# Cutting the MLP products into segments and spreading the scan rounds between them, in a four-layer kernel on one core

### What is the reference?

```python
# layer 0 (RWKV time mix and channel mix), per head of 8 features
def step(s, rkvw):
    r_t, k_t, v_t, w_t = rkvw
    a = k_t[:, :, :, None] * v_t[:, :, None, :]
    out = jnp.einsum('bhk,bhkd->bhd', r_t, u * a + s)
    return (a + w_t[:, :, :, None] * s, out)
_, outs = jax.lax.scan(step, s0, xs)
att = ((a4 - m) * jax.lax.rsqrt(var + EPS)).reshape(b, l, E) * gn_w + gn_b   # norm of each head
x = x + att * g @ Wo.T
xn2 = _ln(x, ln2_w, ln2_b); sx2 = _token_shift(xn2, state[:, i0])
x = x + sigmoid(xr @ ffn_Wr.T) * (square(relu(xk @ ffn_Wk.T)) @ ffn_Wv.T)
# layer 1: cross attention on ctx, 32 heads of 8 with 8 key heads, and a layer norm
# layer 2: x is normed, attends to ctx with 16 heads of 16, and then
hidden = out @ cproj_w + cproj_b + residual
y = layer_norm(hidden, ln2_w, ln2_b)
y = gelu(y @ fc_w + fc_b, approximate=True)        # 256 -> 1024
y = y @ proj_w + proj_b                            # 1024 -> 256
x = hidden + y
# layer 3: x attends to [ctx, x] with 16 heads of 16, rmsnorm, and then
out = gelu(out @ mlp_w1 + mlp_b1) @ mlp_w2 + mlp_b2   # 256 -> 1024 -> 256
return out + residual
```

### What does the change do?

The list is written anew from `x_kv2` on. The four scan rounds, which lay in the second attention and just behind it, now lie from the middle of that attention to the end of `x_proj`, with the pieces of `x_fc` and `x_proj` between them. `y_mean`, `y_var`, `y_gate` and `y_wo`, which lay around `x_fc` and `x_proj`, now lie between the first steps of the third attention, and `y_turn2`, `y_mix_k` and `y_mix_r` later in it. `x_fc` and `x_m1` are cut into four pieces of one PSUM bank each, `x_proj` and `x_m2` into four pieces of a half bank's half contraction each; `y_kv` lies between the first two pieces of `x_m1`. The instructions of the pieces are those of before. The products for repeat and sum are as they were.

```diff
-    "y_proj 1", *steps_of(1, 13, 13), "x_out1", "y_proj 2", "x_kv2", "x_turn3", "y_rep 0", "x_q2", "y_proj 3",
-    *steps_of(2, 0, 1), "y_rep 1", "y_p 0", *steps_of(2, 2, 3), "y_col 0", "y_rep 2", "y_p 1", *steps_of(2, 4, 4),
-    "y_col 1", "y_rep 3", *steps_of(2, 5, 6), "y_p 2", *steps_of(2, 7, 7), "y_bonus", *steps_of(2, 8, 8), "x_half2",
-    "x_out2", "y_p 3", "y_col 2", "y_col 3", "x_turn4", "y_mean", "x_fc", "y_var", "x_proj", "y_gate", "x_kc3",
-    "x_turn5", "y_wo", "x_qkv3", *steps_of(3, 0, 2), "y_turn2", *steps_of(3, 3, 4), "y_mix_k", *steps_of(3, 5, 6),
-    "y_mix_r", *steps_of(3, 7, 11), "x_half3", *steps_of(3, 12, 13), "x_out3", "y_rk", "x_turn6", "y_kv", "x_m1",
-    "x_m2",
+    "y_proj 1", *steps_of(1, 13, 13), "x_out1", "y_proj 2", "x_kv2", "x_turn3", "x_q2", "y_proj 3",
+    *steps_of(2, 0, 3), "y_rep 0", *steps_of(2, 4, 6), "y_p 0", "y_bonus", *steps_of(2, 7, 8), "x_half2",
+    "x_out2", "y_rep 1", "y_col 0", "x_turn4", "x_fc 0", "y_p 1", "x_fc 1", "y_rep 2", "x_fc 2", "y_col 1",
+    "x_fc 3", "y_p 2", "x_proj 0", "y_rep 3", "x_proj 1", "y_col 2", "x_proj 2", "y_p 3", "x_proj 3",
+    "x_kc3", "y_col 3", "x_turn5", "x_qkv3", "y_mean", *steps_of(3, 0, 0), "y_var", *steps_of(3, 1, 2), "y_gate",
+    *steps_of(3, 3, 3), "y_wo", *steps_of(3, 4, 6), "y_turn2", *steps_of(3, 7, 8), "y_mix_k", *steps_of(3, 9, 10),
+    "y_mix_r", *steps_of(3, 11, 11), "x_half3", *steps_of(3, 12, 13), "x_out3", "y_rk", "x_turn6", "x_m1 0",
+    "y_kv", *parts_of("x_m1", 1, 3), *parts_of("x_m2"),
...
-            def hidden(j, name, w):
-                for k in range(MI // MH):
-                    pe.wait_ge(*spare(j, name, k))
-                    for e in range(MH):
...
+            def hidden(j, name, w, k):
+                pe.wait_ge(*spare(j, name, k))
+                for e in range(MH):
+                    m = MH * k + e
+                    ins = columns(bank(name, k)[:, e * T:(e + 1) * T], lambda c: w[:, c, m * P:(m + 1) * P],
+                                  lambda c: xT[:, c])
+                ins.then_inc(fills(name, k), 1)
...
+            def mlp_product(j, name, w, hidden_of, part):
+
+                if part == 0:
+                    pe.wait_ge(*spare(j, name))
+                p, first = part // 2, part % 2 * MI // 2
+                for m in range(first, first + MI // 2):
+                    if p == 0 and m % MH == 0:
+                        pe.wait_ge(*taken(j, hidden_of, m // MH))
+                    ins = pe.matmul(bank(name)[:, p * E:(p + 1) * E], hT[:, m, p * P:(p + 1) * P], w[:, m],
+                                    start=m == 0, stop=m == MI - 1)
+                if part == 3:
+                    ins.then_inc(fills(name), 1)
```

More of the change, by code:

```diff
@@ L75, in steps_of, with parts_of @@
     return [f"x_att{layer} {s}" for s in range(first, last + 1)]
+def parts_of(segment, first=0, last=3):
+    return [f"{segment} {k}" for k in range(first, last + 1)]
 ORDER = [
@@ L141, in psum_plan @@
         "x_half2": [("cproj",)],
-        "x_turn4": [("xn4T",)], "x_fc": [("fc", m) for m in range(MI // MH)], "x_proj": [("proj",)],
+        "x_turn4": [("xn4T",)], **{f"x_fc {m}": [("fc", m)] for m in range(MI // MH)}, "x_proj 0": [("proj",)],
         "x_turn5": [("x5T",)], "x_kc3": [("k3", c) for c in range(C)], "x_qkv3": [("q3",)] + [("v3", p) for p in range(NP)],
-        "x_half3": [("out3",)], "x_turn6": [("xn6T",)], "x_m1": [("m1", m) for m in range(MI // MH)], "x_m2": [("m2",)],
+        "x_half3": [("out3",)], "x_turn6": [("xn6T",)], **{f"x_m1 {m}": [("m1", m)] for m in range(MI // MH)}, "x_m2 0": [("m2",)],
         "y_turn": [("crow",), ("xn1T",)], "y_maa": [("maa",)], **{f"y_x5 {n}": [("x5", m)] for n, (m, _) in enumerate(MIX)},
@@ L160, in psum_plan @@
         else:
-            if kind == "x_m2":
+            if segment == "x_m2 0":
                 turn["x"] += 2
@@ L689, in x_att2, with x_fc @@
                         key_block(2, n + 2, L)
-            def x_fc(j):
+            def x_fc(j, k):
+                if k > 0:
+                    return
                 pool.wait_ge(sig["z_ready_x"], nth(j, "z_ready_x", 3 * NP))
@@ L929, in x_turn4, with hidden, x_fc @@
                 per_chunk(j, ("xn4T",), lambda c: xT[:, c], lambda c: dict(bias=col(2, "ln2_b", c), scale=col(2, "ln2_w", c)))
-            def hidden(j, name, bias):
+            def hidden(j, name, bias, k):
                 table(GELU_TANH)
-                for k in range(MI // MH):
-                    act.wait_ge(*full(j, name, k))
-                    for e in range(MH):
[L936 to L942, removed]
+                act.wait_ge(*full(j, name, k))
+                for e in range(MH):
+                    m = MH * k + e
+                    ins = act.activation(hT[:, m], bank(name, k)[:, e * T:(e + 1) * T], ACT.Gelu_apprx_tanh,
+                                         bias=bias[:, m:m + 1])
+                ins.then_inc(drains(name, k), 1)
+            def x_fc(j, k):
+                hidden(j, "fc", fc_b, k)
             def x_turn5(j):
@@ L960, in x_turn6, with x_m1 @@
                 per_chunk(j, ("xn6T",), lambda c: xT[:, c], lambda c: dict(scale=col(3, "postnorm_w", c)))
-            def x_m1(j):
-                hidden(j, "m1", m1_b)
+            def x_m1(j, k):
+                hidden(j, "m1", m1_b, k)
             run(act, {"y_norm": y_norm, "y_wo": y_wo, "x_out1": x_out1, "x_out2": x_out2, "x_out3": x_out3, "y_turn": y_turn, "y_maa": y_maa, "y_proj": y_proj, "y_rep": y_rep, "y_mean": y_mean,
@@ L1343, in x_proj, with x_fc @@
-            def x_proj(j):
-                mlp_product(j, "proj", proj_w, "fc")
+            def hidden(j, name, w, k):
+                pe.wait_ge(*spare(j, name, k))
+                for e in range(MH):
+                    m = MH * k + e
+                    ins = columns(bank(name, k)[:, e * T:(e + 1) * T], lambda c: w[:, c, m * P:(m + 1) * P],
+                                  lambda c: xT[:, c])
+                ins.then_inc(fills(name, k), 1)
+            def x_fc(j, k):
+                if k == 0:
+                    pe.wait_ge(*taken(j, "xn4T"))
+                hidden(j, "fc", fc_w, k)
@@ L1347, in x_turn5, with x_proj @@
+            def x_proj(j, part):
+                mlp_product(j, "proj", proj_w, "fc", part)
             def x_turn5(j):
@@ L1404, in x_turn6, with x_m1, x_m2 @@
                 turn(j, "xn6T", z_tok)
[L1406 to L1411, removed]
+            def x_m1(j, k):
+                if k == 0:
+                    pe.wait_ge(*taken(j, "xn6T"))
+                hidden(j, "m1", m1_w, k)
+            def x_m2(j, part):
+                mlp_product(j, "m2", m2_w, "m1", part)
             run(pe, {"y_turn": y_turn, "y_maa": y_maa, "y_x5": y_x5, "y_proj": y_proj, "y_bonus": y_bonus, "y_rep": y_rep,
@@ L1648, in x_out2, with x_proj @@
                 norm(j, b_tok, z_tok, "x", 3, EPS5)
-            def x_proj(j):
-                add_product(j, "proj", b_tok, 3)
+            def x_proj(j, part):
+                if part == 3:
+                    add_product(j, "proj", b_tok, 3)
             def x_qkv3(j):
@@ L1670, in x_out3, with x_m2 @@
                 norm(j, c_tok, z_tok, "x", 4, EPS6, rms=True)
-            def x_m2(j):
-                add_product(j, "m2", b_tok, 5)
+            def x_m2(j, part):
+                if part == 3:
+                    add_product(j, "m2", b_tok, 5)
             run(dve, {"y_norm": y_norm, "y_shift": y_shift, "y_x5": y_x5, "y_proj": y_proj, "y_bonus": y_bonus,
```

### What does the profiler show before the change?

How to read it: one execution, slowest core, us unless ns; L and a number is a source line. 1 busy time by engine, 2 the same in 40 slices (tenths; PEclk the granted TensorE clock), 3 DMA queues, 4 the chain that set the end, 5 groups by cost and what they waited for, 6 DMA issues and landing times.

```text
span 2698.2 us, 44296 instructions
## 1 busy us (share of the span) xinstructions
PE 2402.1 (89%) x15363; PEld 1656.6 (61%) x15363; DVE 1345.8 (50%) x2579; ACT 1191.0 (44%) x2428; POOL 837.5 (31%) x659
## 2 busy tenths in 40 slices
PE   4698998989989899998999989898998999989878
PEld 3466665665667566675666657666675666657645
DVE  1564454546545464454645545464454645545443
ACT  2244544435444444444444444444444444444343
POOL 4242241323313332142422423233132422423222
PEclk8899999999999999999999999999999999999999
DMA  6000000000000000000000000000000000000000
GB/s 172 13 5 5 17 5 17 1 5 17 5 17 1 13 9 5 17 5 13 5 5 17 5 17 1 13 9 5 17 5 13 5 5 17 5 17 1 5 1 5
DMA packets 82349, 34.75 MB, mean 13 GB/s; under 512 B 61668, under 2 KB 81416, under 8 KB 82184
## 3 DMA queue, kind: packets, MB, share of 16 engines
q1 hardware_dynamic: 80564, 30.85, 4.5%
q10 hardware_dynamic: 1620, 1.27, 0.2%
HBM read 27.91 MB, written 4.19 MB: 12 GB/s over the span
## 4 chain that ended last, share of the span: by engine, by line
PE 48%; issue 27%; DVE 17%; ACT 4%; POOL 4%; DVEq 0%; POOLq 0%; ACTq 0%
PE bank L1001 18%; PE bank L1339 5%; DVE mx L1601 4%; PE bank L1260 3%; PE bank L1054 3%; DVE scan L1540 3%; PE bank L1222 3%; DVE probs L1605 3%; PE bank L1149 2%; PE bank L1372 2%; PE bank L1104 2%; DVE scan L1533 2%; PE bank L1282 2%; POOL b_tok L631 1%; DVE sx L1480 1%
## 5 line engine op out<-in xcount | busy, mean ns | idle before, releaser
L671 POOL TENSOR_TENSOR arena<-arena,head 128x512 f32<-128x512 f32 (+1 forms) x224 | 351.9, 1597 | 666.3 <-ACT arena L746 372.2
L867 ACT ACTIVATE probs<-probs 128x512 f32<-128x512 f32 x320 | 201.4, 629 | 358.4 <-DVE probs L1605 358.4
L1601 DVE TENSOR_REDUCE mx<-bank 128x8 f32<-128x512 f32 (+1 forms) x320 | 219.3, 685 | 135.3 <-PE bank L1222 81.5
L1149 PEld LDWEIGHTS bank<-ident,probs 128*128 128x128 f32 x1280 | 144.4, 141 | 196.2 <-issue 103.1
L746 ACT ACTIVATE probsT<-bank 128x512 f32<-128x512 f32 x320 | 189.0, 591 | 166.7 <-PE bank L1149 165.5
L1605 DVE TENSOR_TENSOR probs<-bank,mx 128x512 f32<-128x512 f32 x320 | 221.2, 691 | 19.1
L1592 DVE TENSOR_TENSOR b_tok<-bank,b_tok 128x512 f32<-128x512 f32 x64 | 44.2, 691 | 372.6 <-PE bank L1339 278.1
L1149 PE MATMUL bank<-ident,probs 128*128 128x128 f32 x1280 | 203.5, 282 | 24.0 <-DVE o_tok L1620 23.9
L646 POOL TENSOR_TENSOR scan<-scan,rT 128x512 f32<-128x512 f32 x128 | 188.9, 1495 | 111.3 <-DVE scan L1540 111.3
L1260 PE MATMUL bank<-arena,qT 128*64 128x512 f32 x768 | 207.1, 618 | 0.0
L1540 DVE TENSOR_TENSOR_SCAN scan<-decay,scan 128x520 f32<-128x520 f32 x128 | 183.7, 1474 | 0.0
(11 more groups left out here) (224 smaller groups left out, 4542.1 us busy)
## 6 DMA issues: line engine op xcount, KB each, us to landing
Kaug<-in_mask_Bx1xSxS_ff SPq DMA_DIRECT2D x64, 128.0 KB, 2.7
x_tok<-in_x SPq DMA_DIRECT2D x16, 256.0 KB, 2.7
ctx_tok<-in_ctx SPq DMA_DIRECT2D x16, 256.0 KB, 2.7
out<-b_tok SPq DMA_DIRECT2D x16, 256.0 KB, 2.2
m_w<-in_L_xattn_mlp_w SPq DMA_DIRECT2D x2, 1024.0 KB
fc_w<-in_L_xattn_fc_w SPq DMA_DIRECT2D x1, 1024.0 KB
proj_w<-in_L_xattn_proj_w SPq DMA_DIRECT2D x1, 1024.0 KB
crow<-in_ctx SPq DMA_DIRECT2D x32, 4.0 KB
```

The costliest lines, as they stand in the source:

```text
L671: pool.tensor_tensor(dst, src[:, None, :].to_broadcast([P, CH, n_keys]), head16[:, :, None].to_broadcast([P, CH, n_keys]), ALU.mult)\
L867: act.activation(slot, slot, ACT.Exp).then_inc(sig[f"exp{layer}"], 1)
L1149: ins = pe.transpose(bank("T", layer, n)[:, m * P:(m + 1) * P], probs[n % 3][:, m * P:(m + 1) * P], ident[:])
L1601: dve.tensor_reduce(top, scores, AX, ALU.max).then_inc(sig["vector_step_x"], own_x.one())
```

### How long did it take before?

| | |
|---|---|
| time, median of 3 | 2704.75 us (2703.71 to 2713.35) |
| profiled execution | 2700.05 us, its span 2698.2 us, mean granted clock 0.978 |
| busy, share of the span | TensorE matmul 89%, VectorE 50%, ScalarE 44%, GpSimd 31% |
| one tile, 938.00 to 1099.06 us | 161.06 us, TensorE busy 147.20 us, clock 0.98 |
| one matmul of fc or m1, proj or m2 (mean) | 384 ns, 379 ns |
| VectorE's maximum and subtraction of a score tile (mean) | 685 ns and 691 ns |
| ScalarE's exponential of a score tile (mean) | 629 ns |

### What did the forecast say?

TensorE was taken to bound the kernel at about 161 us per group of four sequences. Gains of 4.6 us against costs of 8.1 left 3.5 us per tile, times 15 to 16: 54 us slower, 2756 us, range 2705 to 2800.

### Faster or slower?

New time over old: 1.0843, so slower.

The changed kernel takes 2935.56 us (median of 4, 2930.3 to 2938.99) against 2705.2 us before: ratio 1.0843, 95% interval 1.0816 to 1.0871. It is slower by 230 us. The forecast was slower by 51 us.

A forecast was written before the change was run, and what follows sets the result against it.

The forecast's parts named there:

- the three transposes: x_turn3, x_turn4, x_turn5: TensorE waits for an evacuation of two halves behind each, costing 1.2, 0.8 net and 0.8 us per tile.
- The bare first steps of the second attention: Start of the second attention: its bare first steps add 0.4 us per tile.
- The kv product: Behind the first piece of m1 its wait shrinks to that for xn6T: minus 0.4 us per tile.
- Its first gap: Third attention: 5.2 us of group norm chain and score tile 1 against about 3 us of TensorE work, 2.3 idle.
- two dips of the clock: At the third layer norm's cproj stretch and the kv product: clock perhaps holds, gaining 1.3 and 1.65 us per tile.
- the one long gap: Third attention, behind the group norm chain's gap: slower clock costs 1.5 us more per tile.
- The strongest case for the other side: Softmax steps: small products cost nothing, both clock dips vanish, 2.5 us per tile won, 2665 us; faster had chance 0.20.

### Why the direction was right and the size was wrong

**The main cause.** The change took the chain of layer 0's group norm (mean product, square, variance product, logarithm, exponential, multiplication, scale, gate, output product) out of its cover. Before, the fc product, 7 us of TensorE work that needs nothing from that chain, stood between its two products, and the proj product, another 7 us, behind the second. Afterwards it stood between the first softmax steps of the third attention, where the engines are tied to each other step by step. Each engine works through its list in order, so VectorE and ScalarE stood still with softmax work at hand and TensorE ran dry. Moving the norm and what follows it alone, with everything else as before, made the kernel take 2897.6 us in place of 2704.9: 192.7 of the 230 us lost. With only VectorE's multiplication of the chain set behind two score tiles, the changed kernel took 2875.4 us, 60 less. Setting the whole chain directly ahead of the attention gave back 39 of the 230 us; there its tail, a layer norm on VectorE, still held up the first softmax step, and TensorE waited 3.7 us for it in 13 of 15 tiles. So the move is the cause; how much of it is the lost cover and how much the softmax steps as neighbours stays open.

**Half of the loss is clock.** TensorE is busy for 124 us more with the same instructions and idle for 110 us more. When it was kept busy through the gaps with repeats that change nothing, the kernel became 86 us faster (2849.6 us) with the clock at 0.978 on average, as in the kernel before. The repeats could only add work, so the clock costs at least these 86 us.

**Two thirds of the idle time were forecast.** The forecast's waits add up to 4.9 us per tile more idle, and the trace has 7.2. One by one: 1.2, 0.8 net and 0.8 us for the three transposes that nothing stands behind any more, so that TensorE waits for their evacuation; measured were waits of 1.35, 1.19 (where the mean product had waited 0.44 before) and 0.69 us. The bare first steps of the second attention were put at 0.4; TensorE waits 0.95 us there for GpSimd's key block. The kv product (layer 0's last one) behind the first piece of m1 was to save 0.4; the idle time from y_rk to the tile's end fell by 0.3. In the third attention 3.4 were forecast and 4.8 measured. Its first gap was put at 2.3 us and is 3.9 us, for this reason above all: VectorE's multiplication was priced at 0.7 us, as in the kernel before, where it runs alone; here GpSimd is building key blocks at the same time, and it takes 2.2 us. That makes the chain 1.5 us longer. And a later wait, 1.85 us for an exponential whose score tile VectorE takes only behind layer 0's token shift (the VectorE work of y_turn2), was not in the sum at all.

**The step that failed is the clock.** The forecast booked 2.95 us per tile as won because two dips of the clock would close (to 0.62 behind the wait ahead of cproj, to 0.53 at the kv product), and only 1.5 us as lost behind the one long gap: a net gain of 1.45. Measured, TensorE is busy for 8.1 us per tile more than before with the same work: 5.5 in the third attention, 1.0 in the stretch behind it, the rest around the second attention and the products. That miss of 9.6 us per tile is most of the distance between the forecast of 3.5 us and the measured 15.3. Three parts of it can be sized by an estimate from the trace: half of TensorE's busy time while the granted clock stood at the lower of its two levels, over 15 tiles.

- The dips were read in one tile that has both. In the kernel before, the clock fell behind the wait ahead of cproj in 8 of 15 tiles and at the kv product in 5, and together that cost 1.4 us per tile; no more was to be won. Neither closed: the first grew from 0.8 to 1.6 us per tile (its wait of 2.1 us only moved forward, ahead of the second attention's value products), the second stayed at 0.6.
- Behind the long gap, up to the gap of 1.85 us, the clock cost 2.6 us per tile, where 1.5 were booked.
- From the gap of 1.85 us to the end of the tile it cost 4.8 us (the kernel before has 0.6 there, all at the kv product), and the forecast had neither this gap nor its clock.

Each gap was priced alone, by its own length. The price was not fixed by that: when one table load less had cut the long gap from 3.9 to 2.0 us, the gap of 1.85 us stood there as before, yet from it to the end of the tile the clock cost 2.7 us and not 4.8.

**A slip in the sum.** The forecast's net of 3.5 us per tile gave 54 us, which on 2704.75 us is 2759 us; it named 2756. This changes nothing.

**The strongest case for the other side did not come.** It had small products fill waits of the softmax steps. Two of them did run there with waits of only 0.19 and 1.09 us of their own. But the work of ScalarE and VectorE that feeds them stood ahead of softmax work in those engines' lists and made a longer wait, 3.9 us, and neither dip of the clock vanished.

**The spread scan rounds and the cut products** would be the remaining 38 us (230 less 193), if the two add. They don't quite: with the first repeat product back between the third transpose and q2, and the last sum product back behind the fifth transpose, the changed kernel took 2880.4 us, 55 us less. So the order of the scan's small products cost about as much as is left. No run has the cut products, or kv between the pieces of m1, by themselves.

In this case's rows the clock is full until a gap, 0.56 behind one of 3.9 us and 0.52 behind one of 1.85 us. The Trainium skill, page "TensorE: Matmul & The Clock Gate", section "What's actually happening", says "the default state is throttled, and activity releases the throttle"; the run with repeats agrees, since activity without any use held the clock at 1.00 where it had been 0.56 and 0.52.

VectorE's multiplication by the inverse deviation took 0.69 us in all 16 tiles of the kernel before, where GpSimd was idle, and 2.21 us in 15 of 16 in the changed kernel, where GpSimd was at work. The Trainium skill, page "SBUF — State Buffer", section "Who interferes with whom", has a VectorE instruction with two SBUF inputs contend with a GpSimd instruction that reads SBUF, and an exclusive lock instead of a shared bandwidth. The trace agrees: the multiplication of two SBUF tiles took 2.21 us, GpSimd's key block ended at 1133.31, and the multiplication ended 0.55 us later, while VectorE's subtraction that reads PSUM took its 0.69 us beside GpSimd's next block. No run here separates what this costs the kernel from the rest of the gap.

### What carries over to other kernels?

A chain that hops between engines needs a long block of independent work of the bottleneck engine at each hop; before moving it, ask what covered it, and don't put it ahead of steps in which the in-order engines already wait for each other. Count a gap of the bottleneck engine twice, once as idle time and once as the slower clock behind it, and take the clock's price as a mean over many tiles, since one tile shows dips that others don't have. A product covers only what stands around it in the list: when a chain moves away from a large product, cutting that product into pieces doesn't help it.

### What did the runs show of the hardware that was not expected?

- One table load of 1.28 us taken out of a chain was worth 5 us per tile (2935.6 to 2852.8 us): the gap of 3.9 us became 2.0 us, and the clock stayed at 1.00 behind it in 13 of 15 tiles, where it had fallen in all 15.
- The same wait in every tile does not bring the same clock in every tile: behind the wait of 2.07 us ahead of cproj the clock of the kernel before fell in 7 of the 14 tiles that have it.
- Useless work made the kernel faster: repeated transposes and small products in three gaps per tile took 2935.6 us to 2849.6 us.
- VectorE's multiplication of two SBUF tiles of 128x512 took 0.69 us alone and 2.21 us (median of 16) beside GpSimd's block of 128x1024. With the chain ahead of the attention, the second of two TENSOR_SCALAR instructions of 128x256 took 1.98 us beside such a block and 0.41 us in the two tiles where it ran ahead of the block.
